# Splitting the transposing transfer of the quantized activations, with new orders on four queues, in an attention and FP4 feed-forward kernel

## The chip, the cores and the metric

The kernel runs on one core of a Trainium2 chip. A core has five engines with a queue each: TensorE (PE in the profile: matmuls, and PEld for their weight loads), VectorE (DVE), ScalarE (ACT), GpSimd (POOL) and SyncE (SP), which here issues nearly all the DMAs. Each engine works through its own queue in order; between engines only semaphores order the work. The metric is the device time of one launch in microseconds (us). Lower is better.

## The reference

The input x has 4 x 2048 rows of 512 numbers, ctx has 4 x 77 rows. Two residual blocks follow each other:

```python
x = x + attention(layernorm(x), ctx, ctx, mask)      # 16 heads of 32, 77 keys, bias on q, k, v, o
x = x + ffn(layernorm(x))

def fp4_quant_dequant(x):                            # blocks of 16 along the last axis
    scale = maximum(max(abs(xb)) / 6, 1e-12)
    return GRID[searchsorted(MID, abs(xb / scale))] * sign(xb) * scale

def fp4_linear(x, w):
    return einsum('bsk,nk->bsn', fp4_quant_dequant(x), fp4_quant_dequant(w))

h = silu(fp4_linear(x, w_gate)) * fp4_linear(x, w_up)     # 512 -> 1408, twice
ffn = fp4_linear(h, w_down)                               # 1408 -> 512
```

## The kernel before

The 8192 rows are 64 tiles of 128 rows. Values that go through TensorE are kept as two 16-bit halves, a high one (index HI) and a low one (LO), which together are close to fp32. Attention products take three products of halves (PRODUCTS), the quantized ones two (PAIRS: high with high, low with low).

A prologue (up to about 190 us) transposes and quantizes the weights and runs the first tiles between them. Then one function per engine, `step(e, d, f, a, b, n, m)`, is run for 60 steps by `tiles` (L308), most of them in a loop. One step works on seven tiles at once: m = s+4 is normed for the first time, n = s+3 is in scores and softmax, b = s+2 in the weighted values, a = s+1 in the output projection, second norm and quantization of x, f = s in the gate and up products, d = s-1 in the quantization of h, e = s-2 in the down product. A tail (L1004, L1369, L1883, L568) finishes the last tiles.

The order inside a step is written out by hand for every engine, and a wait at the head of a queue holds all that is behind it:

- TensorE, `step` at L910: `queries(n)`; `clear_scores`; gate/up chunk 0 of f; `scores(n)`; `projection(a)`; `down(e)`; chunk 1; `weighted_values(b)`; chunks 2 and 3. A chunk (`gate_up_chunk`, L846) is 16 matmuls of 352 columns. Chunks 0, 1 and 3 share PSUM banks 0 and 1, so chunk 1 waits for `h_chunk(f, 0)`, chunk 3 for `h_chunk(f, 1)` and chunk 0 for the chunk 3 of the tile before. Chunk 0 also waits for the transposed x, `xqT_loaded` (L920).
- VectorE, `step` at L1688, 34 instructions. `top`, `scale_h`, `row_top`, `row_inverse`, `divide`, `snap`, `rescale_h` and `half_rest` quantize h (128 x 1408), the same names with `xj` quantize x (128 x 512); `maximum` is the row maximum of half the scores, `h_chunk` multiplies a chunk's silu with its up product, `probabilities_low`, `half_low`, `half_rest` make low halves, `tile_out` adds the down product.
- ScalarE, `step` at L1224: the mask, both normalisations (`normed`, `normed_second`), `exponentials_first` (8 of the 16 heads, after `maximum(n, 0)`) and `exponentials_second` (the other 8, after `maximum(n, 1)`), the four `silu_chunk`, the codes of the quantization and the high halves (`xq_high`, `h_high`, `o_high`, `probabilities_high`). Exp and silu use different tables, so two table loads fall in a step.
- GpSimd, `step` at L705: `x_bias(a)` (adds the output bias to the residual), `first_rstd`, `h_scale`, `second_rstd`, `h_back_scale`. The change leaves it alone.
- SP, `step` at L468: loads and stores, and six transposing DMAs a step: normed x, probabilities of either half of the heads (pair 0 and 1), quantized x, attention output, quantized h. `after` (L394) is a wait.

`xq_transposed(a)` (L441) waits for the low half of x, the last to be made, and for all the gate and up products of the tile before (whose copy it overwrites), and then sends both halves in one transfer. In a chunk the loops are

```python
for kc in range(KC):
    for i, j in PAIRS:
        for which, ps in ((0, gate_ps[c]), (1, up_ps[c])):
            ins = pe.matmul(ps[:, 0:CW], left[:, i, kc, :], wguT[:, which, j, kc, cols], ...)
```

Of the kernel before, what the change touches and what calls it, by code (L numbers as in the profile page):

```python
# [73 lines left out]
def xattn_fp4_ffn_kernel(nc, x, ctx, mask, wq, bq, wk, bk, wv, bv, wo, bo, w_gate, w_up, w_down, out):  # L74
# [5 lines left out]
    KC = D // P  # L80
# [34 lines left out]
    with ExitStack() as es:  # L115
# [99 lines left out]
        for size in (w_size, w_size, c_size, k_size, v_size, w_size):  # L215
# [17 lines left out]
         xnT_loaded, oT_loaded, xqT_loaded, pT0_loaded, pT1_loaded, hT_loaded, hT_late_loaded, waits_passed) = (  # L233
# [3 lines left out]
                 "xnT_loaded oT_loaded xqT_loaded pT0_loaded pT1_loaded hT_loaded hT_late_loaded waits_passed").split())  # L237
# [11 lines left out]
        (gu_ps, silu_done, h_done, h_val, h_coded, h_ready, h_hi, h_lo,  # L249
         down_done, out_ready, dve_step, pool_step) = (sem(n) for n in (  # L250
             "gu_ps silu_done h_done h_val h_coded h_ready h_hi h_lo "
# [68 lines left out]
        def _(sp):  # L320
# [120 lines left out]
            def xq_transposed(a):  # L441
# [26 lines left out]
            def step(n, j, values=None, keys=None):  # L468
                e, d, f, a, b, m = (existing(n + ahead) for ahead in (-5, -4, -3, -2, -1, 1))
                n = existing(n)  # L470
                if e is not None:
                    load_x1(e)
                if m is not None:
                    if existing(m + 1) is not None:
                        load_x(m + 1)
                    normed_transposed(m)
                if keys is not None:
                    after(s_ps, GH * n + GH)
                    load_keys(keys)
                if n is not None and existing(n + 1) is not None:  # L480
                    if keys is not None:
                        after(k_loaded, 16 * (keys + 1))
                    load_mask(n + 1, j + 1 if keys is None else 0)
                if a is not None:
                    store_x1(a)
                    if existing(a + 1) is not None:
                        load_residual(a + 1)
                if e is not None:
                    store_out(e)
                if values is not None:  # L490
                    after(pv_done, 2 * n)
                    load_values(values)
                if n is not None:
                    probabilities(n, 0)
                if a is not None:
                    xq_transposed(a)
                if b is not None:
                    o_transposed(b)
                if d is not None:
                    h_transposed(d)  # L500
                if n is not None:
                    if values is not None:
                        after(v_loaded, V_LOADS * (values + 1))
                    probabilities(n, 1)
# [265 lines left out]
        def _(pe):  # L770
# [139 lines left out]
            def step(e, d, f, a, b, n, m):  # L910
                if n is not None:
                    at_least(pe, x1_done, n - 2)
                    queries(n, range(GROUPS))
                    if d is not None:
                        pe.wait_ge(h_done, d * CHUNKS + 3)
                    if a is not None:
                        pe.wait_ge(o_ready, a + 1)
                    clear_scores()
                if f is not None:
                    pe.wait_ge(xqT_loaded, 16 * f + 16)  # L920
                    at_least(pe, h_done, f * CHUNKS)
                    gate_up_chunk(xqT, 0)
# [68 lines left out]
            pe.wait_ge(xqT_loaded, 16)  # L991
            gate_up_chunk(xqT, 0)
# [17 lines left out]
            pe.wait_ge(xqT_loaded, 16 * TILES - 32)  # L1010
            gate_up_chunk(xqT, 0)
# [12 lines left out]
            pe.wait_ge(xqT_loaded, 16 * TILES - 16)  # L1024
            gate_up_chunk(xqT, 0)
# [27 lines left out]
        def _(act):  # L1053
# [165 lines left out]
            def xq_high(a):  # L1219
                act.wait_ge(xq_ready, a + 1)  # L1220
                at_least(act, xqT_loaded, 16 * a)
                act.activation(xq_h[:, HI], xq, ACT.Copy, scale=1.0 / SPLIT).then_inc(xq_hi, 1)

            def step(e, d, f, a, b, n, m):  # L1224
                if n is not None:
                    q_high(n)
                    masked(n)
                if m is not None:
                    normed(m)
                    normed_high(m)  # L1230
                if d is not None:
                    h_codes(d)
                if f is not None:
                    silu_chunk(f, 0)
                if n is not None:
                    exponentials_first(n)
                    exponentials_second(n, range(2))
                    probabilities_high(n, 0)
                    exponentials_second(n, range(2, GROUPS))
                    probabilities_again(n, 0)  # L1240
                if a is not None:
                    normed_second(a)
                if f is not None:
                    silu_chunk(f, 1)
                if a is not None:
                    x_codes(a)
                if n is not None:
                    probabilities_high(n, 1)
                if b is not None:
                    o_high(b)  # L1250
                if f is not None:
                    silu_chunk(f, 2)
                if a is not None:
                    xq_high(a)
                if n is not None:
                    probabilities_again(n, 1)
                if d is not None:
                    h_high(d)
                if f is not None:
                    silu_chunk(f, 3)  # L1260
# [140 lines left out]
        def _(dve):  # L1401
# [286 lines left out]
            def step(e, d, f, a, b, n, m):  # L1688
# [4 lines left out]
                if m is not None:  # L1693
                    first_norm(m)
                if d is not None:
                    top(hj)
                if m is not None:
                    first_norm_end(m)
# [4 lines left out]
                if n is not None:  # L1703
                    q_low(n)
                if d is not None:
                    divide(hj)
                if m is not None:
                    half_low(xn_h, xn, xn_hi, xn_lo, m)
                if n is not None:
                    maximum(n, 0)  # L1710
                    maximum(n, 1)
                if a is not None:
                    residual(a)
                    second_norm(a)
                    second_norm_end(a)
                if f is not None:
                    h_chunk(f, 0)
# [3 lines left out]
                if n is not None:  # L1721
                    probabilities_low(n, 0)
                if e is not None:
                    tile_out(e)
# [5 lines left out]
                if f is not None:  # L1730
                    h_chunk(f, 1)
                if b is not None:
                    sums_inverse(b)
                    normalised(b)
                if a is not None:
                    snap(xj)
                    rescale(xj)
                if n is not None:
                    probabilities_low(n, 1)
# [4 lines left out]
                if a is not None:  # L1744
                    half_rest(xq_h, xq, xq_hi, xq_lo, a)
                if d is not None:
                    half_rest(h_h, hq, h_hi, h_lo, d)
                if f is not None:
                    h_chunk(f, 3)
# [233 lines left out]
```

## Time and profile before

| | |
|---|---|
| device time, median of 3 runs | 1689.21 us (1687.62 to 1690.19) |
| the profiled execution | 1687.9 us |
| its span in the trace | 1686.1 us |
| TensorE busy | 1458.9 us, 87% of the span |
| VectorE busy | 1488.0 us, 88% |
| ScalarE busy | 1263.8 us, 75% |
| GpSimd busy | 393.8 us, 23% |
| mean busy share of the 16 DMA engines by queue q1 | 70.3% |
| TensorE clock | full from about 216 us to 1605 us |

The span is what the trace covers; the device time lies 1.8 us above it. Two engines are busy for almost nine tenths of the span, and a third for three quarters. Busy shares alone don't say which of them sets the time: each stands idle a little in each step, and what counts is what it waits for then. Matmuls overlap in the pipeline, so the start of one group to the start of the next is the better measure of TensorE's time. The steady part repeats almost exactly from step to step.

### The profile page before, as it was taken

The numbers are of one execution on the slowest core, as the hardware profiler recorded it, in microseconds if no ns is written. First come the engines' busy times: TensorE is split into PE (matmuls) and PEld (weight loads), VectorE is DVE, ScalarE is ACT, GpSimd is POOL, SyncE is SP. The second block draws the span as 40 slices with busy tenths as digits, with TensorE's granted clock in tenths as the row PEclk, the third lists the DMA queues.
The fourth block names the chain that finished last, engine by engine and source line by source line (L and its number), as shares of the span: only waits on it lengthen the run. The fifth ranks groups of instructions, "written<-read, shape, count | busy, mean of one in ns | idle before, by whom it ended". The sixth has DMA issues, their size and how long they took to land.

```text
span 1686.1 us, 43867 instructions
## 1 busy us (share of the span) xinstructions
PE 1458.9 (87%) x15235; PEld 936.0 (56%) x15300; DVE 1488.0 (88%) x2436; ACT 1263.8 (75%) x2415; POOL 393.8 (23%) x635
## 2 busy tenths in 40 slices
PE   3655799999999999999999999999999999999686
PEld 3343455665556555566555666556665566655443
DVE  5799699999999999999999999999999999999775
ACT  4666677788777887778877788777787777887531
POOL 5232222222222222222222122221212212122120
PEclk7876899999999999999999999999999999999999
DMA  7545687777786777777777767787777777677624
GB/s 250 198 127 121 120 167 167 160 162 176 165 179 160 162 173 172 168 158 160 174 178 172 157 160 167 173 173 156 166 169 177 173 159 161 161 178 163 141 74 95
DMA packets 718018, 272.71 MB, mean 162 GB/s; under 512 B 667578, under 2 KB 669526, under 8 KB 717982
## 3 DMA queue, kind: packets, MB, share of 16 engines
q1 hardware_dynamic: 716814, 272.06, 70.3%
q10 hardware_dynamic: 1168, 0.20, 0.1%
q8 instruction: 19, 0.31, 0.1%
q14 instruction: 17, 0.14, 0.0%
HBM read 73.75 MB, written 34.86 MB: 64 GB/s over the span
## 4 chain that ended last, share of the span: by engine, by line
DVE 37%; ACT 33%; issue 18%; DMA 4%; PE 3%; another core or an unknown queue 1%; DVEq 1%; ACTq 1%; SPq 1%; POOL 0%; POOLq 0%
ACT probs L1147 12%; DVE h_room L1495 7%; DVE h_sc L1459 6%; ACT h_room L1213 5%; ACT p_h L1170 5%; ACT L1147 5%; DVE h_room L1648 4%; ACT silu_g L1141 3%; DVE h_sc L1491 3%; ACT q_room L1205 3%; DVE x_sc L1459 3%; DVE q_room L1628 3%; DVE ln_stats L1612 2%; PE psum L777 2%
## 5 line engine op out<-in xcount | busy, mean ns | idle before, releaser
L851 PE MATMUL psum<-wguT,t_room 128*128 128x352 f16 x4096 | 647.5, 314 | 94.5 <-DMA t_room<-halves 78.5
L851 PEld LDWEIGHTS psum<-wguT,t_room 128*128 128x128 f16 x4096 | 392.5, 98 | 318.5 <-issue 86.7
L777 PE MATMUL psum<-wdT,ph_room 128*128 128x512 f16 x1408 | 317.6, 382 | 8.5 <-DMA ph_room<-h_room 4.3
L1147 ACT ACTIVATE probs<-psum,neg_max 128x77 f32<-128x77 f32 x1024 | 234.8, 350 | 4.9 <-DVE neg_max L1654 4.2
L777 PEld LDWEIGHTS psum<-wdT,ph_room 128*128 128x128 f16 x1408 | 138.3, 98 | 177.4 <-issue 9.4
L686 POOL TENSOR_TENSOR io_room<-io_room,bo_all 128x512 f32<-128x512 f32 x64 | 82.6, 1290 | 595.9 <-DVE h_room L1648 568.7
L777 PE MATMUL psum<-t_room,wqT 128*128 128x128 bf16 x3072 | 198.4, 221 | 0.0
L777 PEld LDWEIGHTS psum<-t_room,wqT 128*128 128x128 bf16 x3072 | 187.8, 99 | 3.0
L777 PE MATMUL psum<-woT,t_room 128*128 128x512 bf16 x704 | 166.5, 386 | 12.2 <-issue 10.1
L1141 ACT ACTIVATE silu_g<-psum,w_back 128x352 f32<-128x352 f32 x256 | 139.7, 546 | 21.6 <-PE psum L851 20.7
L1065 ACT ACTIVATE h_code<-h_room 128x1408 f16<-128x1408 bf16 (+2 forms) x94 | 107.6, 1151 | 62.1 <-DVE h_room L1495 62.1
L1187 ACT ACTIVATE io_room<-io_room,ln_shift,ln_rstd 128x512 f32<-128x512 f32 x64 | 52.2, 815 | 128.7 <-POOL ln_shift L676 128.7
L1648 DVE TENSOR_TENSOR h_room<-psum,silu_g 128x352 f32<-128x352 f32 x256 | 132.9, 519 | 12.8 <-ACT silu_g L1141 12.6
L1411 DVE SCALAR_TENSOR_TENSOR h_room<-h_room 128x1408 f16<-128x1408 f16 x64 | 104.0, 1625 | 26.0 <-ACT h_room L1213 26.0
L676 POOL TENSOR_SCALAR ln_shift<-ln_mean_var,ln_rstd 128x1 f32<-128x1 f32 x128 | 117.6, 919 | 12.6
L777 PEld LDWEIGHTS psum<-woT,t_room 128*128 128x128 bf16 x768 | 71.0, 99 | 85.2 <-issue 6.3
L672 POOL TENSOR_TENSOR ln_var_eps<-ln_mean_var,eps 128x1 f32<-128x1 f32 x128 | 25.0, 196 | 395.7 <-DVE ln_mean_var L1678 338.3
L1406 DVE TENSOR_TENSOR p_h<-probs,p_h 128x624 bf16<-128x624 f32 x128 | 103.9, 812 | 15.2 <-ACT p_h L1164 15.1
L1506 DVE TENSOR_TENSOR h_room<-h_code,h_sc 128x1408 f32<-128x1408 f16 x64 | 104.0, 1625 | 6.8 <-DVE h_code L1502 0.5
L1176 ACT CAST t_room<-psum 128x512 bf16<-128x512 f32 x64 | 37.5, 586 | 89.2 <-PE psum L777 89.2
L1495 DVE SCALAR_TENSOR_TENSOR h_room<-h_room,h_sc 128x1408 f32<-128x1408 f32 x64 | 103.2, 1612 | 0.1
L1459 DVE TENSOR_REDUCE h_sc<-h_room 128x88 f32<-128x1408 f32 x64 | 102.6, 1603 | 0.1
(135 smaller groups left out, 2295.8 us busy)
## 6 DMA issues: line engine op xcount, KB each, us to landing
io_room<-in_x_dram SPq DMA_DIRECT2D x128, 256.0 KB, 2.9
x_scratch<-x_new SPq DMA_DIRECT2D x64, 256.0 KB, 2.1
x_cur<-x_scratch SPq DMA_DIRECT2D x64, 256.0 KB, 2.7
out_dram<-io_room SPq DMA_DIRECT2D x64, 256.0 KB, 2.0
t_room<-halves SPq DMA_TRANSPOSE x192, 3.4
raw<-in_L_ffn_w_down_dram SPq DMA_DIRECT2D x4, 704.0 KB, 6.8
raw<-in_L_ffn_w_gate_dram SPq DMA_DIRECT2D x11, 256.0 KB, 2.6
raw<-in_L_ffn_w_up_dram SPq DMA_DIRECT2D x11, 256.0 KB, 2.9
```

Of the source, the lines that this page charges most:

```text
L676: own.did(pool.tensor_scalar(shift, mean_var[:, 0:1], rstd, -1.0, ALU.mult, ALU.mult), done, value)
L777: ins = pe.matmul(dst, left(i), right(j), start=first and n == 0, stop=last and n == len(terms) - 1)
L851: ins = pe.matmul(ps[:, 0:CW], left[:, i, kc, :], wguT[:, which, j, kc, cols], start=(kc == 0 and i == HI), stop=(kc == KC - 1 and i == LO))
L1065: act.activation(dst, truncated(val), ACT.Copy, scale=CODE_SCALE).then_inc(done, 1)
L1141: act.activation(silu_g[:, c % 2, :], gate_ps[c][:, 0:CW], ACT.Silu, scale=w_back[:, GATE_UP:GATE_UP + 1]).then_inc(silu_done, 1)
L1147: ins = act.activation(probs[:, h, 0:KEYS], score_ps[:, r, g, :], ACT.Exp, bias=neg_max[:, h:h + 1])
L1406: return own.did(dve.tensor_tensor(dst, ps, high, ALU.subtract), signal, value)
L1411: return own.did(dve.scalar_tensor_tensor(dst, high, 1.0 - SPLIT, whole, ALU.mult, ALU.add), signal, value)
L1459: step_of(job, dve.tensor_reduce(job.sc[:, 0, 0:job.nb], blocks(job.src), AX_X, ALU.max, apply_absolute_value=True))
L1495: step_of(job, dve.scalar_tensor_tensor(blocks(job.val), blocks(job.src), job.gain * TIES_DOWN, spread(job.sc, 2, job.nb), ALU.mult, ALU.m ...
L1506: step_of(job, dve.tensor_tensor(blocks(job.res), blocks(job.code), spread(job.sc, row, job.nb), ALU.mult), job.done)
L1648: own.did(dve.tensor_tensor(h[:, c * CW:(c + 1) * CW], up_ps[c][:, 0:CW], silu_g[:, c % 2, :], ALU.mult), h_done, f * CHUNKS + (c + 1))
```

## The change

A new semaphore pair: `xqh_loaded` for the high half of the transposed x, `gu_hi` for "all high products of a tile's four chunks are done". `xq_transposed` becomes two transfers. The high one waits for the high half and `gu_hi`, the low one for what the whole one waited for. In a chunk, the loop over the halves moves outside the loop over kc, so 8 high products come first and 8 low ones after them, and in chunk 0 the low ones have their own wait. The number of matmuls is the same. VectorE, ScalarE and SP get new orders inside `step`; the order of TensorE's groups, GpSimd, the prologue and the tail stay, apart from the two-part transfer and wait.

```diff
+            def xq_high_transposed(a):
+                after(xq_hi, a + 1)
+                after(gu_hi, a)
+                transposed(xqT[:, HI], xq_h[:, HI], xqh_loaded)
+
+            def xq_low_transposed(a):
                 after(xq_lo, a + 1)
                 after(gu_ps, a * CHUNKS)
-                transposed(xqT.rearrange("p s k t -> p (s k) t"), xq_h.rearrange("p s d -> p (s d)"), xqT_loaded)
+                transposed(xqT[:, LO], xq_h[:, LO], xqT_loaded)
...
-            def gate_up_chunk(left, c):
+            def gate_up_chunk(left, c, f=None):
                 cols = slice(c * CW, (c + 1) * CW)
-                for kc in range(KC):
-                    for i, j in PAIRS:
+                for i, j in PAIRS:
+                    if f is not None:
+                        pe.wait_ge(xqh_loaded if i == HI else xqT_loaded, 16 * f + 16)
+                    for kc in range(KC):
...
+                    if i == HI and c == CHUNKS - 1:
+                        ins.then_inc(gu_hi, 1)
```

The orders inside a step, before and after (calls whose tile doesn't exist are left out at the ends):

```
SP before:  load_x1(e), load_x(m+1), normed_transposed(m), load_mask(n+1), store_x1(a),
            load_residual(a+1), store_out(e), probabilities(n,0), xq_transposed(a),
            o_transposed(b), h_transposed(d), probabilities(n,1)
SP after:   load_x(m+1), normed_transposed(m), load_mask(n+1), load_x1(e), load_residual(a+1),
            xq_high_transposed(a), xq_low_transposed(a), o_transposed(b), store_out(e),
            h_transposed(d), store_x1(a), probabilities(n,1), probabilities(n,0)

ScalarE before: q_high, masked, normed, normed_high, h_codes, silu 0, exps first,
            exps second (2 groups), p_high 0, exps second (2 groups), p_again 0, normed_second,
            silu 1, x_codes, p_high 1, o_high, silu 2, xq_high, p_again 1, h_high, silu 3
ScalarE after:  q_high, masked, normed, silu 0, normed_high, exps first, h_codes,
            exps second (all), normed_second, p_high 1, silu 1, x_codes, p_high 0, p_again 1,
            o_high, xq_high, silu 2, silu 3, h_high, p_again 0

VectorE before: first_norm, top h, first_norm_end, scale_h, row_top, row_inverse, q_low,
            divide h, half_low xn, maximum 0, maximum 1, residual, second_norm, second_norm_end,
            h_chunk 0, snap h, rescale_h, p_low 0, tile_out, top x, scale, inverse, divide x,
            h_chunk 1, sums_inverse, normalised, snap x, rescale x, p_low 1, half_low o,
            h_chunk 2, half_rest x, half_rest h, h_chunk 3
VectorE after:  first_norm, first_norm_end, q_low, top h, maximum 0, scale_h, row_top,
            row_inverse, divide h, residual, half_low xn, second_norm, second_norm_end,
            maximum 1, h_chunk 0, snap h, rescale_h, top x, scale, inverse, divide x,
            sums_inverse, normalised, h_chunk 1, tile_out, snap x, rescale x, p_low 0,
            half_low o, h_chunk 2, half_rest x, p_low 1, h_chunk 3, half_rest h
```

## Rows read from the trace of the kernel before

**Rows 1.** Waits, 400 to 1500 us (engine, line, released by: total, times, longest).

```profile
PE psum L851 <- DMA t_room<-halves: 61.9, 47, 1.7
DVE x_sc L1459 <- ACT q_room L1205: 33.2, 47, 0.7
DVE h_room L1411 <- ACT h_room L1213: 15.8, 48, 0.3
DVE p_h L1406 <- ACT p_h L1164: 10.6, 47, 0.3
```

**Rows 2.** Grouped instructions, 400 to 1500 us (busy, mean ns | idle before): `residual`.

```profile
L1670 DVE TENSOR_TENSOR x_new<-psum,io_room 128x512 f32<-128x512 f32 x47 | 32.5, 692 | 5.3
```

**Rows 3.** Timeline of VectorE (start, us, instruction): `first_norm` in steps 2 and 59.

```profile
215.11 0.69 DVE L1612 BATCH_NORM_STATS2 ln_stats<-io_room 128x6 f32<-128x512 f32 x1
1545.70 0.68 DVE L1612 BATCH_NORM_STATS2 ln_stats<-io_room 128x6 f32<-128x512 f32 x1
```

**Rows 4.** Timeline of VectorE in one steady step.

```profile
915.35 0.68 DVE L1612 BATCH_NORM_STATS2 ln_stats<-io_room 128x6 f32<-128x512 f32 x1
915.95 1.60 DVE L1459 TENSOR_REDUCE h_sc<-h_room 128x88 f32<-128x1408 f32 x1
...
921.47 1.50 DVE L1654 TENSOR_REDUCE neg_max<-psum 128x8 f32<-128x616 f32 x2
...
925.75 1.62 DVE L1506 TENSOR_TENSOR h_room<-h_code,h_sc 128x1408 f32<-128x1408 f16 x1
...
936.72 1.63 DVE L1411 SCALAR_TENSOR_TENSOR h_room<-h_room 128x1408 f16<-128x1408 f16 x1 [0.33 <-ACT h_room L1213]
```

**Rows 5.** Timeline of ScalarE in the same step.

```profile
924.12 2.70 ACT L1147 ACTIVATE probs<-psum,neg_max 128x77 f32<-128x77 f32 x12
...
928.90 0.83 ACT L1205 ACTIVATE q_room<-x_new,ln_shift,ln_rstd 128x512 f32<-128x512 f32 x1
...
935.31 1.38 ACT L1213 ACTIVATE h_room<-h_room 128x1408 f16<-128x1408 f32 x1
936.59 0.54 ACT L1141 ACTIVATE silu_g<-psum,w_back 128x352 f32<-128x352 f32 x1
```

**Rows 6.** Timeline of TensorE in the same step.

```profile
916.71 2.56 PE L851 MATMUL psum<-wguT,t_room 128*128 128x352 f16 x16 [1.30 <-DMA t_room<-halves]
919.57 0.61 PE L892 MATMUL psum<-k_cur,t_room 32*128 32x77 bf16 x48 [0.30 <-DVE t_room L1406]
...
922.71 4.91 PE L777 MATMUL psum<-wdT,ph_room 128*128 128x512 f16 x22
...
930.66 4.93 PE L851 MATMUL psum<-wguT,t_room 128*128 128x352 f16 x32
...
938.45 0.31 PE L881 MATMUL psum<-zeros_b 32*128 32x308 bf16 x4
```

**Rows 7.** Timeline of SP's queue; x2 is quantized x and attention output.

```profile
936.62 2.66 SPq L405 DMA_TRANSPOSE t_room<-halves  x2
939.53 2.94 SPq L405 DMA_TRANSPOSE ph_room<-h_room  x1
```

**Rows 8.** DMA issues by tile on the page: median us from issue to landing.

```profile
t_room<-halves SPq DMA_TRANSPOSE x192, 3.4
...
ph_room<-p_h SPq DMA_TRANSPOSE x128, 4.3
...
ph_room<-h_room SPq DMA_TRANSPOSE x64, 4.5
```

**Rows 9.** Timeline, all engines: GpSimd beside VectorE, steady step first, then tail.

```profile
915.61 1.27 POOL L686 TENSOR_TENSOR io_room<-io_room,bo_all 128x512 f32<-128x512 f32 x1 [9.62 <-DVE h_room L1648]
...
925.78 1.73 POOL L676 TENSOR_SCALAR ln_shift<-ln_mean_var,ln_rstd 128x1 f32<-128x1 f32 x1
...
1614.55 1.26 POOL L686 TENSOR_TENSOR io_room<-io_room,bo_all 128x512 f32<-128x512 f32 x1 [2.04 <-DMA io_room<-in_x_dram]
1614.71 1.65 DVE L1495 SCALAR_TENSOR_TENSOR q_room<-q_room,x_sc 128x512 f32<-128x512 f32 x1
```

More of the change, by code:

```diff
@@ L470, in step @@
                 n = existing(n)
-                if e is not None:
-                    load_x1(e)
+                if m is not None and existing(m + 1) is not None:
+                    load_x(m + 1)
                 if m is not None:
-                    if existing(m + 1) is not None:
-                        load_x(m + 1)
                     normed_transposed(m)
@@ L483, in step @@
                     load_mask(n + 1, j + 1 if keys is None else 0)
+                if e is not None:
+                    load_x1(e)
+                if a is not None and existing(a + 1) is not None:
+                    load_residual(a + 1)
+                if a is not None:
+                    xq_high_transposed(a)
+                if a is not None:
+                    xq_low_transposed(a)
+                if b is not None:
+                    o_transposed(b)
+                if e is not None:
+                    store_out(e)
+                if d is not None:
+                    h_transposed(d)
                 if a is not None:
                     store_x1(a)
[L486 to L489, printed above, removed]
                 if values is not None:
@@ L493, in step @@
                 if n is not None:
[L494 to L500, printed above, removed]
+                    probabilities(n, 1)
                 if n is not None:
@@ L503, in step @@
                         after(v_loaded, V_LOADS * (values + 1))
-                    probabilities(n, 1)
+                    probabilities(n, 0)
             gate_up_rows(1)
@@ L1220, in xq_high @@
                 act.wait_ge(xq_ready, a + 1)
+                at_least(act, xqh_loaded, 16 * a)
                 at_least(act, xqT_loaded, 16 * a)
@@ L1247, in step @@
                 if n is not None:
-                    probabilities_high(n, 1)
+                    probabilities_high(n, 0)
+                    probabilities_again(n, 1)
                 if b is not None:
                     o_high(b)
+                if a is not None:
+                    xq_high(a)
                 if f is not None:
                     silu_chunk(f, 2)
[L1253 to L1256, printed above, removed]
+                    silu_chunk(f, 3)
                 if d is not None:
                     h_high(d)
-                if f is not None:
-                    silu_chunk(f, 3)
+                if n is not None:
+                    probabilities_again(n, 0)
             act.wait_ge(kv_stored, 32)
@@ L1694, in step @@
                     first_norm(m)
+                    first_norm_end(m)
+                if n is not None:
+                    q_low(n)
                 if d is not None:
                     top(hj)
-                if m is not None:
-                    first_norm_end(m)
+                if n is not None:
+                    maximum(n, 0)
                 if d is not None:
@@ L1702, in step @@
                     row_inverse(hj, d)
-                if n is not None:
-                    q_low(n)
-                if d is not None:
                     divide(hj)
+                if a is not None:
+                    residual(a)
                 if m is not None:
                     half_low(xn_h, xn, xn_hi, xn_lo, m)
-                if n is not None:
-                    maximum(n, 0)
-                    maximum(n, 1)
                 if a is not None:
-                    residual(a)
                     second_norm(a)
                     second_norm_end(a)
+                if n is not None:
+                    maximum(n, 1)
                 if f is not None:
@@ L1720, in step @@
                     rescale_h(hj, d)
[L1721 to L1724, printed above, removed]
                 if a is not None:
@@ L1729, in step @@
                     divide(xj)
-                if f is not None:
-                    h_chunk(f, 1)
                 if b is not None:
@@ L1734, in step @@
                     normalised(b)
+                if f is not None:
+                    h_chunk(f, 1)
+                if e is not None:
+                    tile_out(e)
                 if a is not None:
@@ L1745, in step @@
                     half_rest(xq_h, xq, xq_hi, xq_lo, a)
+                if n is not None:
+                    probabilities_low(n, 1)
+                if f is not None:
+                    h_chunk(f, 3)
                 if d is not None:
                     half_rest(h_h, hq, h_hi, h_lo, d)
-                if f is not None:
-                    h_chunk(f, 3)
                 own.restart()
```

38 lines of the change are left out of this document (19 added, 19 removed).

## The prediction

> **What bounds the kernel now.** The views were read in this order: the engines' shares (above), the waits of the steady part, the timeline of one step engine by engine, SP's queue, and GpSimd beside VectorE. All times in us.
>
> The step first. `first_norm` starts at 215.11 in step 2 and at 1545.70 in step 59 [rows 3]: 57 steps in 1330.59, so a step is 23.34. About 59 of the 60 steps run like this; the time of the kernel is 59 steps plus prologue and tail, which keep their orders. Whatever the change brings is 59 times what it takes off 23.34.
>
> Now what each engine waits for. TensorE stops once a step for the transposed x, 61.9/47 = 1.32 [rows 1], and 0.30 ahead of the scores [rows 6]. Without these a step would be 21.7 of TensorE's work. VectorE stops four times: for the normalised x1 (33.2/47 = 0.71), for the high half of h (0.33), for the high half of the probabilities (0.23) [rows 1], ahead of `residual` (5.3/47 = 0.11) [rows 2]. That is 1.38. A stop costs a little more than it shows: `top h` starts 0.60 behind `first_norm`, which lasts 0.68 [rows 4], so an instruction whose inputs are ready starts 0.08 before the end of the one in front, and each of the four stops gives that up (0.32). VectorE's own work is 23.34 - 1.38 - 0.32 = 21.64 a step.
>
> So two engines have floors of 21.7 and 21.6, and the step takes 23.34. No engine is full: they take turns. VectorE waits for ScalarE at places where ScalarE has just waited for VectorE, and TensorE waits for x, which is VectorE's low half plus a transfer. The transfer is issued at 936.62 [rows 7] and takes 3.4 to land [rows 8]: 940.0, where TensorE, done with its clears at 938.76 [rows 6], starts chunk 0. That is the change's target, but the order of VectorE and ScalarE must give too, as taking 1.3 from TensorE alone would meet their ring.
>
> **The change part by part.** I place VectorE's 34 instructions in the new order with the distances between starts that the timeline of the old step shows [rows 4] (34 starts, the first and the last but one among them) and set t = 0 at `first_norm`, and ask at each wait whether the other engine is there.
>
> *VectorE's sum.* An instruction that needs the one directly before it starts about 0.02 to 0.04 after its end in place of 0.08 before. Ten neighbours of that kind are in the old order, eleven in the new one (`first_norm_end` and `divide h` come directly behind what they need, `second_norm` no longer does). One more costs 0.1: floor 21.64 + 0.1 = 21.74; placed one by one it comes to 21.8, which I use. Main stations: `q_low` 0.8, `top h` 1.4, `maximum 0` 2.9, `divide h` 4.9, `residual` 6.5, `maximum 1` 8.5, `h_chunk 0` 9.2, `rescale_h` 10.3, `top x` 11.9, `h_chunk 1` 14.7, `half_rest x` 18.5, `h_chunk 3` 19.8, `half_rest h` 20.3 to 21.9.
>
> That row has a page against it: the Trainium skill, VectorE: DVE Perf Modes, "The DRAIN you can't avoid", says that VectorE empties its pipeline between operations and that a semaphore after each costs nothing extra. By it the extra neighbour would be free and the floor 21.7. The trace disagrees by the 0.60 against 0.68 above [rows 4].
>
> *ScalarE against it.* `maximum 1` ends at 9.3. Then 8 exponentials at 0.21 (12 take 2.70, the last one 0.35 of it [rows 5]) = 1.7, `normed_second` 0.83 [rows 5]: 11.9, with 0.1 for the hand-overs. VectorE wants `top x` at 11.87. So the largest stop of today (0.71) shrinks to some 0.05 to 0.1. Before it ScalarE has slack of some 0.5: its mask, norm, silu 0, table load, 8 exponentials and `h_codes` end at about 8.8. After it silu 1 ends at 14.3 (`h_chunk 1` at 14.7), `xq_high` at 17.5 (`half_rest x` at 18.5), silu 2 at 18.0 (`h_chunk 2` at 18.1, the narrowest), silu 3 at 18.5, and `h_high` (1.38 [rows 5]) at 19.8, against `half_rest h` at 20.3. ScalarE still loads two tables a step, one ahead of silu 1, one ahead of the exponentials.
>
> *TensorE against it.* `h_chunk 3` ends at t = -1.5, `h_chunk 0` at 9.8, `h_chunk 1` at 15.2. Chunk 0 starts at -0.7, its successor (scores) 2.4 later, the down product 3.0 after that at 4.7 (2.86 less the 0.30 stop, then 3.14 [rows 6]), chunk 1 at 9.8, chunk 3 at 15.4, end 17.8; queries and clears take 3.3 (938.76 less 935.43, where chunks 2 and 3 end [rows 6]): chunk 0 at 21.1. Scores end at 2.5, `maximum 0` wants them at 2.9: slack 0.4.
>
> *The two transfers.* The high half may go once `xq_high` (17.5) and chunk 3's high products (16.7) are done: issue 17.7. The low one needs `half_rest x` (19.2): issue 19.4. No half-size transfer is in the trace; the bounds for one are the whole one's 3.4 and, by the line through 4.3 for double the size [rows 8], 2.8 or a bit less. I take 2.9, as the line is the nearer guide. High lands at 20.6 (bounds 20.5 to 21.1) and is wanted at 21.1; low lands at 22.3 (22.2 to 22.8) and is wanted 8 matmuls after the start, at 22.3. At the late bound TensorE stops 0.5, mostly inside its slack of 0.4. So the 1.32 goes.
>
> *SP.* A whole transfer holds SP 1.33 (2.66 for two [rows 7]), so two halves cost SP 1.3 to 2.6, I take 1.8. Attention output follows at 20.4, `store_out` at 21.7. The transposed h comes 0.2 after `half_rest h`: issued at 0.3 of the next step, lands 4.5 later [rows 8] at 4.8, wanted at 4.7; chunk 1 waits for `h_chunk 0` anyway, so 0.2 is hidden. `store_x1`, now behind it, is issued at 3.3 and must land before `residual` at 6.5 (slack about 1). Both probability transfers follow: issued at 3.7 and 5.7, landing by 10.2, wanted by the weighted values at 12.2. Their new place costs nothing while that 2.0 of cover lasts. `normed_transposed` waits at SP's head till 8.0; behind it stand mask, x1 and residual loads, none wanted before 13. The loop order inside a chunk leaves the matmuls and weight loads as they are; one wait and one semaphore more cost between nothing and 0.1, beside TensorE's slack.
>
> *Sum.* 21.8 + 0.07 (`top x`) + 0.08 for other small hand-overs, loop ends and the four batch changes = 21.95. 23.34 - 21.95 = 1.39, times 59 = 82. In the tail, the weighted values of the last tile wait for both probability transfers; these used to end 8.7 after `half_rest h` and now 10.2, and the end of VectorE's step no longer trails it by 0.5: +1.9. Profiled execution 1687.9 - 82 + 1.9 = 1607.8; the median of the runs lies 1.3 above that execution: 1609.
>
> **The rivals.** *Part of the stops stay* (0.18). Five hand-overs above have covers of 0.1 to 0.5, all of one ring; if they miss by as much, some 0.5 stays: 22.5 a step, 49.6 saved, less 1.9: 1641. For it: several covers are as small as my errors. Against: most lie beside each other, not in a row.
>
> *GpSimd's part of the second norm is held* (0.08). Three small GpSimd instructions follow `second_norm_end`. The last took 1.73 when it began beside `rescale_h` (925.75) and ended 0.14 after it [rows 4, 9]. In the new order it would begin at 9.6, 0.7 ahead of `rescale_h` but just at `snap h`. If snap holds it into `rescale_h`, it ends at 12.0, `top x` starts at 13.0 instead of 11.9: 22.95 a step, saving 23 less 1.9: 1668.
>
> *`x_bias` gets in front of `half_rest h`, the slower side* (0.06). `x_bias` lasts 1.27 and is released by `h_chunk 3`, today behind everything [rows 9]. Now `half_rest h` follows `h_chunk 3`. In the tail a VectorE `divide x`, started beside an `x_bias` (1614.55 to 1615.81), took 1.65 and ended at 1616.36 [rows 9]: VectorE is held by GpSimd too. If the high half of h is ready when `h_chunk 3` ends, VectorE is first and nothing is lost but GpSimd's time. If it comes more than about 0.2 later, `x_bias` is first and `half_rest h` starts 1.3 to 1.5 late: 21.95 + 1.5 = 23.45 a step, +6.5 and the tail's 1.9: 1698. It decides where ScalarE's cover of 0.5 at `h_high` is used up. Against it: after a late start VectorE is behind and ScalarE ready the next time. The Trainium skill, SBUF — State Buffer, "SBUF: two separate sides", has this as a rule: the port pair of VectorE and GpSimd is an exclusive lock, and whichever starts first keeps it for its whole instruction. By that rule this rival hangs on who starts first, and the trace agrees (1.65).
>
> *The probability transfers come late* (0.03): if SP's transfers ran one after the other (4.5 + 4.3 + 4.3) in place of overlapping, the last would land at 13.4, after 12.2: 1.2 a step: 23.15, 1680 or so. Against it: two transfers were issued in 2.66 and TensorE had the first 3.4 after its issue [rows 7, 8].
>
> That the change does nothing (0.03) would need the 1.3 to come back elsewhere in full.
>
> **How the numbers follow.** Forecast 0.62, with 21.8 to 22.25 a step: 1600 to 1627. The others as given. Range 1597 to 1650: the lower end is VectorE's floor with no stop and no loss in the tail, the upper takes in most of the first rival and leaves out about 0.2. A change of 0.2% (3.4) is about what a measurement of this kernel can tell from none. Faster by more: 0.62 + 0.18 + 0.08 + 0.03 less a little for their edges, 0.89; within 0.2%: 0.04; slower: 0.07.
>
> **What would show it.** Right: steps of 21.8 to 22.2; no wait of gate/up matmuls for t_room over 0.3; VectorE's stop at L1459 for L1205 under 0.2; `half_rest h` without a stop; L676 never at 1.73. Wrong: a step over 22.5; a stop of VectorE at `half_rest h` beside `x_bias`; TensorE waiting for ph_room; SP late with `store_x1`.

## The result and the profile after

| | before | after |
|---|---|---|
| device time, median of 4 runs | 1689.32 us (1687.62 to 1690.19) | 1666.48 us (1664.87 to 1668.43) |
| ratio | | 0.9869, 95% interval 0.9855 to 0.9883 |
| span of the profiled execution | 1686.1 us | 1664.8 us |
| TensorE, VectorE, ScalarE, GpSimd busy | 87%, 88%, 75%, 23% | 88%, 89%, 75%, 28% |

The change makes the kernel 1.3% faster, 23 us. 80 us were forecast, and the range ended at 1650.

Where did the span's 21.3 us come from? Again the starts of `first_norm` in steps 2 and 59, now in the timeline of VectorE after (start, us, instruction):

```profile
217.77 0.68 DVE L1626 BATCH_NORM_STATS2 ln_stats<-io_room 128x6 f32<-128x512 f32 x1
...
1522.50 0.69 DVE L1626 BATCH_NORM_STATS2 ln_stats<-io_room 128x6 f32<-128x512 f32 x1
```

57 steps in 1304.73, against 1330.59 before [rows 3]: 25.9 saved, a mean step of 22.89 in place of 23.34. The steps begin 2.7 later than before. The change does not explain this lag: the prologue's first `first_norm` is already 2.3 late (81.63 against 79.29), in code that is the same, and in the run of e1 below, with the same prologue, the lag was gone (79.37). Over all the kernels traced here that start lies between 79.1 and 82.1. What follows step 59 is 1.9 longer. 25.9 - 2.7 - 1.9 = 21.3.

The mean hides two kinds of steps. Most take 22.3 to 22.9, and at each of the three changes of batch two steps or so take 24.1 to 25.5; before, every one of them took 23.26 to 23.35.

The main waits of VectorE, of TensorE and of SP's queue from 400 to 1500 us after the change (total, times, longest):

```profile
DVE io_room L1699 <- DMA x_cur<-x_scratch: 37.9, 47, 3.5
DVE inv_sum L1638 <- PE psum L877: 4.3, 3, 1.9
DVE neg_max L1668 <- PE psum L907: 1.2, 2, 0.6
```

```profile
PE psum L788 <- DMA ph_room<-h_room: 32.5, 46, 1.0
PE psum L864 <- DVE h_room L1662: 5.3, 6, 1.4
PE psum L877 <- DMA ph_room<-p_h: 4.2, 3, 1.8
```

```profile
SPq L398 <- ACT halves L1234: 200.4, 48, 4.7
SPq L398 <- DVE halves L1425: 8.8, 48, 0.3
```

Everything that bound the old step is gone: TensorE's wait for the transposed x, VectorE's stops for x1, the high half of h and the probabilities [rows 1]. A stop that wasn't there stands in their place: VectorE waits at L1699, `tile_out`, for the load of x1 (`x_cur`), 0.8 a step and up to 3.5. And TensorE now waits 0.7 for the transposed h. SP is not full: it stands idle 4.2 a step for the high half of x.

The chain that ended last says the same in one line of the page; before, it ran through VectorE (37%) and ScalarE (33%), with SP at 1%:

```profile
SPq 45%; DVE 19%; DMA 14%; issue 13%; PE 7%; ACT 2%; POOL 0%; DVEq 0%; ACTq 0%
SPq L405 36%; DMA x_cur<-x_scratch 9%; PE psum L788 3%; DVE p_h L1420 3%; PE psum L864 3%; DVE io_room L1699 3%; DVE halves L1425 3%; DVE halves L1420 2%; DMA ph_room<-h_room 2%; SPq L414 2%; SPq L418 1%; SPq L429 1%; SPq L463 1%; DVE h_roo
```

Here is SP's queue over one step, from the timeline after:

```profile
903.53 4.21 SPq L405 DMA_TRANSPOSE t_room<-halves  x3
907.99 0.37 SPq L463 DMA_DIRECT2D out_dram<-io_room  x1
908.61 2.81 SPq L405 DMA_TRANSPOSE ph_room<-h_room  x1
911.67 0.37 SPq L418 DMA_DIRECT2D x_scratch<-x_new  x1
912.38 4.50 SPq L405 DMA_TRANSPOSE ph_room<-p_h  x2
917.48 0.39 SPq L414 DMA_DIRECT2D io_room<-in_x_dram  x1
918.13 1.25 SPq L405 DMA_TRANSPOSE t_room<-halves  x1
919.63 0.36 SPq L429 DMA_DIRECT2D mask_raw<-in_mask_1x1xSxS_bk_dram  x1
920.47 0.34 SPq L410 DMA_DIRECT2D x_cur<-x_scratch  x1
921.13 0.33 SPq L475 DMA_DIRECT2D io_room<-in_x_dram  x1
```

Its idle stretch lies ahead of this list. From the high half of x (903.53) to x1's load (920.47) SP issues one thing after another; in a usual step its only wait there is some 0.2 for the low half. The load lands 2.6 later, and that is when VectorE goes on, in its timeline:

```profile
922.20 0.51 DVE L1662 TENSOR_TENSOR h_room<-psum,silu_g 128x352 f32<-128x352 f32 x1
923.11 0.75 DVE L1699 SCALAR_TENSOR_TENSOR io_room<-psum,h_unscale,x_cur 128x512 f32<-128x512 f32 x1 [0.40 <-DMA x_cur<-x_scratch]
```

Behind `tile_out` stand `snap` and `rescale` of x. Their result is what `xq_high` and `half_rest` need, and these two are what SP waits for at the start of the list above. That closes a ring: transposed x (two halves), transposed attention output, output store, transposed h, x1 store, two probabilities, x load, normed x, mask, x1 load on SP; the load's landing; `tile_out`, quantized x, its halves; transposed x. The turn shown takes 22.3 (the x1 load before this one was issued at 898.16). Any wait of SP in it is added: at a change of batch SP stands for the keys' load ahead of the mask (up to 2.7 before and 1.9 here), and issues four value loads and waits for them between the probabilities.

### The profile page after: what moved, and what is told of

Read it like the earlier page. It is cut to its first block, busy times and chain, and to the rows that moved or that the text cites. A ratio compares the mean times of both kernels' runs of the same rounds, so it can differ in the third digit from the quotient of the medians.

```text
span 1664.8 us, 44178 instructions
## 1 busy us (share of the span) xinstructions
PE 1472.4 (88%) x15235; PEld 931.6 (56%) x15300; DVE 1487.9 (89%) x2436; ACT 1243.6 (75%) x2415; POOL 468.6 (28%) x635
## 4 chain that ended last, share of the span: by engine, by line
SPq 45%; DVE 19%; DMA 14%; issue 13%; PE 7%; ACT 2%; POOL 0%; DVEq 0%; ACTq 0%
SPq L405 36%; DMA x_cur<-x_scratch 9%; PE psum L788 3%; DVE p_h L1420 3%; PE psum L864 3%; DVE io_room L1699 3%; DVE halves L1425 3%; DVE halves L1420 2%; DMA ph_room<-h_room 2%; SPq L414 2%; SPq L418 1%; SPq L429 1%; SPq L463 1%; DVE h_room L1509 1%; SPq L398 1%
## 5 line engine op out<-in xcount | busy, mean ns | idle before, releaser
L788 PEld LDWEIGHTS psum<-wdT,ph_room 128*128 128x128 f16 x1408 | 133.9, 98 | 234.5 <-DMA ph_room<-h_room 71.1
L697 POOL TENSOR_TENSOR io_room<-io_room,bo_all 128x512 f32<-128x512 f32 x64 | 152.1, 2376 | 292.5 <-DVE h_room L1662 265.8
L703 POOL TENSOR_SCALAR h_sc<-h_sc 128x88 f32<-128x88 f32 x64 | 106.3, 1661 | 215.7 <-DVE h_sc L1505 215.7
L1152 ACT ACTIVATE silu_g<-psum,w_back 128x352 f32<-128x352 f32 x256 | 134.5, 544 | 26.6 <-PE psum L864 25.7
L709 POOL TENSOR_TENSOR h_unscale<-h_sc,out_back 128x1 f32<-128x1 f32 x64 | 12.1, 189 | 398.1 <-remote 394.8
L1668 DVE TENSOR_REDUCE neg_max<-psum 128x8 f32<-128x616 f32 x128 | 99.8, 781 | 3.3 <-PE psum L907 3.3
```

The source lines that it names most:

```text
L697: own.did(pool.tensor_tensor(xb, xb, bo_all[:], ALU.add), xb_ready, a + 1)
L703: own.did(pool.tensor_scalar(h_sc[:, 3, 0:h_top], h_sc[:, 1, 0:h_top], h_sc[:, 2, h_top:h_top + 1], H_GAIN * CODE_GAIN, ALU.mult, ALU.mult ...
L788: ins = pe.matmul(dst, left(i), right(j), start=first and n == 0, stop=last and n == len(terms) - 1)
L1152: act.activation(silu_g[:, c % 2, :], gate_ps[c][:, 0:CW], ACT.Silu, scale=w_back[:, GATE_UP:GATE_UP + 1]).then_inc(silu_done, 1)
```

## The experiments

The theory after this reading: SP's ring sets the step, by the place of one load. Rivals: GpSimd (its lock with VectorE and its second norm; the forecast's rival that gave 1668, close to the measured 1666), the transposed h, and SP's queue being full in any order.

**e1: x1's load first on SP.**

```diff
+                if e is not None:
+                    load_x1(e)
                 if m is not None and existing(m + 1) is not None:
                     load_x(m + 1)
...
-                if e is not None:
-                    load_x1(e)
                 if a is not None and existing(a + 1) is not None:
```

> The changed kernel, with one call moved: SP's load of x1 for the output stands at the head of SP's step again, ahead of the transposed normed x and the mask. Theory SP ring: in the changed kernel VectorE stops at the output addition for this load (0.4 to 0.5 us in a usual step, 3.5 at a batch change), because SP issues it about 17 us after the high half of quantized x became ready, and that half in turn waits for the output addition. With the load ahead the stop at that line goes, a step falls from about 22.4 to 21.9 and the batch changes cost less: 59 steps of 21.9 in place of a mean of 22.9 give about 1666 - 58 = 1608 us. Rival GpSimd theory (the lock between GpSimd and VectorE, and GpSimd's late second norm, set the step): nothing of that is touched, 1660 to 1668 us. Rival hT theory (TensorE's 0.6 us wait for the transposed h sets the step): 1660 to 1668 us.

Measured: 1619.75 (1616.1 to 1620.36), 0.9587 of the kernel before (0.9571 to 0.9603). That is 47 less than the change alone, where the theory said 58. Its steps take 21.8 to 22.1, the batch changes 23.0 to 24.0, for one step each. VectorE's waits, 400 to 1500 us, are down to

```profile
DVE inv_sum L1638 <- PE psum L877: 3.9, 3, 1.8
DVE neg_max L1668 <- PE psum L907: 0.5, 1, 0.5
```

The place of one 0.34 us issue was worth 2.8%. The rivals of GpSimd and of the transposed h are out: nothing of either was moved. TensorE's wait for the transposed h went with the ring, from 32.5 to

```profile
PE psum L788 <- DMA ph_room<-h_room: 5.5, 23, 0.5
```

**e2: the output addition later on VectorE.**

```diff
-                if e is not None:
-                    tile_out(e)
                 if a is not None:
                     snap(xj)
                     rescale(xj)
...
                 if a is not None:
                     half_rest(xq_h, xq, xq_hi, xq_lo, a)
+                if e is not None:
+                    tile_out(e)
                 if n is not None:
                     probabilities_low(n, 1)
```

> The changed kernel, with VectorE's output addition moved behind the rescaling of x and the low half of x; SP's order stays. Theory SP ring: the quantized x no longer waits for the late x1 load, so the ring is cut at its other end: a step of 21.9 to 22.1, 1608 to 1620 us. The x1 load now has 3 us more. Rival GpSimd or hT theory: 1660 to 1668 us, as the position of this one addition does not touch them.

Measured: 1614.54 (1612.84 to 1617.77), ratio 0.9561 (0.9545 to 0.9577), as the theory had it. SP's order is that of the change and x1 comes no earlier, but the addition that needs it now stands 3.4 later, behind all that the transposed x waits for. Nearly all steps take 21.93 or 21.94, and VectorE's only waits are

```profile
DVE inv_sum L1638 <- PE psum L877: 2.3, 3, 1.1
DVE neg_max L1668 <- PE psum L907: 0.2, 1, 0.2
```

Its median is the lowest of the study, 75 below the kernel before and 52 below the change, though its interval overlaps those of e1 and e7. Here VectorE's own work sets the step.

**e3: one transfer again, new orders kept.**

```diff
-                    xq_high_transposed(a)
-                if a is not None:
-                    xq_low_transposed(a)
+                    xq_transposed(a)     # both halves, behind xq_lo and gu_ps
...
-                        pe.wait_ge(xqh_loaded if i == HI else xqT_loaded, 16 * f + 16)
+                        pe.wait_ge(xqT_loaded, 16 * f + 16)
```

> The changed kernel with the quantized x transposed in one transfer again, behind its low half, and one wait in chunk 0; all new orders stay. Theory SP ring: SP saves one transposing issue (about 1.3 us) a step, but starts it behind the low half, about 1.6 us after the high half; the ring gets 0.2 to 0.4 longer and TensorE waits for the whole transfer: 1670 to 1690 us. If the split is what brought the gain (its own purpose), the time goes back to 1685 to 1690 us.

Measured: 1696.32 (1691.79 to 1700.31), ratio 1.0043 (1.0031 to 1.0055): slower than the kernel before. Both expectations missed: it is 6 above the theory's range and as much above the rival's, which had the gain come from the split. TensorE's wait for x is back, larger than it was, and VectorE's for x1's load has shrunk:

```profile
PE psum L863 <- DMA t_room<-halves: 75.6, 47, 3.4
DVE neg_max L1666 <- PE psum L906: 65.7, 47, 3.9
DVE io_room L1697 <- DMA x_cur<-x_scratch: 9.3, 6, 1.9
```

VectorE now waits 1.4 a step for the scores, which stand behind chunk 0 on TensorE. So in this kernel TensorE's wait, and no longer x1's load, holds the usual step, and with the new orders the split is worth 30. The theory had not priced that wait.

**e4: the split alone, old orders.** Against the kernel before:

```diff
-                    xq_transposed(a)
+                    xq_high_transposed(a)
+                    xq_low_transposed(a)
...
-                for kc in range(KC):
-                    for i, j in PAIRS:
+                for i, j in PAIRS:
+                    if f is not None:
+                        pe.wait_ge(xqh_loaded if i == HI else xqT_loaded, 16 * f + 16)
+                    for kc in range(KC):
```

> The kernel before with only the split: two transfers for quantized x, high products first in a chunk, two waits in chunk 0; all orders as before. Theory: the step before is a ring between VectorE and ScalarE of 23.34 us, TensorE's 1.3 us wait for x lies beside it, so the wait gets shorter and the step stays: 1685 to 1692 us. Rival: the wait is in the ring through the scores, then a step loses up to 0.5 us and the time falls to 1660 to 1675 us.

Measured: 1690.56 (1688.07 to 1692.27), ratio 1.0006 (0.9996 to 1.0015): no change, as the theory had it. Its steps take 23.36. TensorE's largest wait, 400 to 1500 us:

```profile
PE psum L905 <- DVE t_room L1416: 67.7, 47, 1.4
```

The 1.3 for the transposed x is gone and 1.4 for `q_low` (L1416, the low half of the queries) stands one group further on. VectorE's three stops for ScalarE are what they were (33.0, 16.9 and 9.9). The target of the change was a wait beside the path, and taking it away alone moves it. The four corners: old orders 1689 and 1691 without and with the split, new orders 1696 and 1666. Neither part makes the kernel faster alone; together they do.

**e5 and e6: one more small load on SP**, in the changed kernel and in e1.

```diff
         zeros_b = sb("zeros_b", [P, P], BF16)
+        mask_pad = sb("mask_pad", [P, KEYS], mask.dtype)
+        pad_loaded = sem("pad_loaded")
...
                     load_mask(n + 1, j + 1 if keys is None else 0)
+                    sp.dma_start(mask_pad[:], mask_t[0]).then_inc(pad_loaded, 16)
```

> The changed kernel with one more small load on SP in every step (the mask once more, 9.6 KB, into a tile nobody reads), between the mask's load and x1's. Theory SP ring: what lies between the transposed x and the x1 load is on the path, so each step gets longer by what SP needs for one such load, 0.5 to 0.65 us (issue 0.36 and the gap to the next): 60 x 0.6 = 35 us, 1666 to about 1700 us. If SP's queue is not in the ring: 1664 to 1668 us.

> The same extra load in the kernel with the x1 load at the head of SP's step. Theory: there SP stands idle for 3 to 4 us a step ahead of the quantized x, so the load costs nothing: 1617 to 1623 us, as without it. If SP's queue as a whole is full in any order: 1650 us or more.

Measured: 1732.8 (ratio 1.0272, 1.0247 to 1.0297) and 1668.13 (0.9877, 0.9851 to 0.9903). Both rose by more than forecast, e5 by 66 in place of 35, and e6, where nothing was to change, by 48. Taken alone this speaks for the rival of a full SP. But the profiles show something else that moved. The transposed h in e6 (the last column is the time to landing) and in e1:

```profile
ph_room<-h_room SPq DMA_TRANSPOSE x64, 5.3
```

```profile
ph_room<-h_room SPq DMA_TRANSPOSE x64, 4.5
```

An edit meant to add 0.4 on SP had made another transfer 0.8 slower. It had also put a tile of 77 bytes per partition in front of `h_room`, `ph_room`, `p_h` and most others.

**e9, e10 and e11: the load without the shift, the shift without the load.** e9 and e10 are e5 and e6 with `mask_pad` allocated last; e11 is e1 with the unused tile at the first place.

```diff
         w_sc = sb("w_sc", [P, 2, 4, HALF // FP4_BLOCK])
+        mask_pad = sb("mask_pad", [P, KEYS], mask.dtype)
```

> The extra small load of the run before, in the changed kernel, but with its 77-byte tile allocated behind all others, so that no other tile moves. In the run before (tile ahead of neg_max) the transposed h took 3.4 us to issue and 5.3 to land in place of 2.8 and 4.5, which the theory did not foresee. If the shifted tiles did that: 2.8 and 4.5 again, and the extra load costs its 0.45 to 0.65 us a step on SP, 1666 + 27 to 39 = 1693 to 1705 us. If the extra load itself does it (it fills a queue): 1725 to 1735 us as before.

> The same in the kernel with the x1 load first. SP ring theory with the layout as the cause of the surprise: the load is hidden in SP's idle stretch, 1617 to 1625 us. If the load itself slows the transposed h: 1660 to 1670 us.

> The kernel with the x1 load first, with an unused 77-byte tile allocated where the first extra-load run had it, and no load into it. If the shift of the tiles behind it is the cause, the transposed h takes 3.4 and 5.3 us and the time is that of the run with the load, 1660 to 1670 us; otherwise 1617 to 1622 us.

Measured: e9 1696.65 (ratio 1.0044, 1.0027 to 1.0061), e10 1620.65 (0.9593, 0.9577 to 0.9609), e11 1665.45 (0.9857, 0.9841 to 0.9874). All three go the theory's way. The load costs the changed kernel 0.0175 of 1689, 30 us or 0.5 a step; it costs e1 0.0006, 1 us. There x1's load stands ahead of the extra one, and SP's idle stretch before the quantized x only shrinks from 3.3 to 2.9 a step. With that the rival of a full SP is out too. VectorE's wait for x1's load in e9, against 37.9 in the changed kernel:

```profile
DVE io_room L1702 <- DMA x_cur<-x_scratch: 62.5, 47, 4.1
```

The shift alone costs e1 0.0270 of 1689, 46 us. The instructions of the transposed h in e11 and in e1, 560 to 900 us (ns min/median/max, first and last start):

```profile
L406 SPq DMA_TRANSPOSE ph_room<-h_room x15: 3412/3458/3519, 564.0 to 881.7; - x15
```

```profile
L405 SPq DMA_TRANSPOSE ph_room<-h_room x15: 2754/2848/2977, 572.0 to 879.8; - x15
```

How 0.6 on SP becomes 0.7 a step (22.6 in place of 21.9) is in part seen. `residual` on VectorE overwrites the x1 that `store_x1` stores, and `store_x1` stands behind the transposed h. In e1 it is issued 4.14 behind `first_norm`, and with 2.2 to land that is 0.15 before `residual`. In e11 VectorE waits 0.4 a step there:

```profile
DVE x_new L1685 <- DMA x_scratch<-x_new: 18.4, 48, 0.8
```

What makes up the rest of the 0.7 stays open.

**e7: both cuts.** e1's edit on SP and e2's on VectorE together.

```diff
+                if e is not None:
+                    load_x1(e)               # head of SP's step
...
+                if e is not None:
+                    tile_out(e)              # VectorE, behind half_rest of x
```

> Both cuts of the ring together, the x1 load first on SP and the output addition late on VectorE. Theory: either alone has cut the ring, VectorE's floor of 21.8 to 21.9 us a step is reached, so together they bring at most the batch changes: 1610 to 1616 us. If the ring had a second part that each left open: below 1605 us.

Measured: 1616.25 (1615.8 to 1619.28), ratio 0.9583 (0.9559 to 0.9607), not to be told from e1 or e2. One cut is enough.

**e8: GpSimd's bias addition set free**, in e2, to price the lock.

```diff
-                    if d is not None:
-                        pool.wait_ge(h_done, d * CHUNKS + CHUNKS)
                     x_bias(a)
```

> The kernel with the late output addition, with GpSimd's wait for the last chunk of h ahead of its bias addition taken away (the addition needs only the loaded residual). The addition then runs while VectorE is in the second half of its step, right behind the output addition. Lock theory: whatever VectorE starts then with two SBUF inputs waits for GpSimd, up to 1.3 us a step: 22.5 to 23.2 us a step, 1645 to 1690 us. If the lock costs VectorE nothing: 1612 to 1617 us.

Measured: 1657.07 (1656.64 to 1657.58), ratio 0.9818 (0.9796 to 0.9841): 43 more than e2, a step of 22.72 in place of 21.93. GpSimd and VectorE in the timeline of e8:

```profile
919.23 1.26 POOL L697 TENSOR_TENSOR io_room<-io_room,bo_all 128x512 f32<-128x512 f32 x1
```

```profile
919.58 2.40 DVE L1423 SCALAR_TENSOR_TENSOR h_room<-h_room 128x1408 f16<-128x1408 f16 x1
```

The addition started 0.35 ahead of `half_rest h`, which then took 2.40 in place of its 1.62: 0.78 more, and 22.72 - 21.93 = 0.79. So this rival of the forecast is a real mechanism with a real price. In the changed kernel its condition is met in two of the 60 steps, right behind the prologue; this is the first:

```profile
215.10 1.27 POOL L697 TENSOR_TENSOR io_room<-io_room,bo_all 128x512 f32<-128x512 f32 x1 [11.65 <-DVE h_room L1662]
```

```profile
215.47 2.38 DVE L1425 SCALAR_TENSOR_TENSOR h_room<-h_room 128x1408 f16<-128x1408 f16 x1 [0.45 <-ACT h_room L1224]
```

## Why the prediction missed

**What held.** The reading of the old step, two engines with floors near 21.7 and a ring between VectorE and ScalarE, fits e4: with the split alone the step stays at 23.36. VectorE's sum in the new order was put at 21.8, and e1, which keeps that order, has steps from 21.80 up. With hand-overs it was 21.95; e2 measures 21.93, but by another split of the terms: it has no stop left in a usual step, and its order is not the one that was added up. The stop at `top x` fell from 0.71 to under 0.1, since ScalarE's 8 exponentials and `normed_second` (916.81 to 919.34) ended just as `top x` started (919.38):

```profile
916.81 1.84 ACT L1158 ACTIVATE probs<-psum,neg_max 128x77 f32<-128x77 f32 x8 [0.75 <-DVE neg_max L1668]
918.48 0.86 ACT L1216 ACTIVATE q_room<-x_new,ln_shift,ln_rstd 128x512 f32<-128x512 f32 x1
```

```profile
919.38 0.69 DVE L1473 TENSOR_REDUCE x_sc<-q_room 128x32 f32<-128x512 f32 x1
```

The transposed x no longer stops TensorE; a half landed in 2.4 to 2.5, where I had taken 2.9 and bounded it at 2.8. The tail was put at 1.9 more, and what follows step 59 is 1.9 longer. The place is right: the last tile's weighted values start 2.3 later behind that step. That the number is met so closely is partly luck, as in e2, with the same tail, the stretch is 0.7 shorter than before.

**The step that failed** is the paragraph on SP, in two ways. Of the 59 between the forecast's span and the measured one, 54 lie in the 57 steps. First, its terms were too small. I put two half-size transfers at 1.8 on SP, though my own bounds went to 2.6: measured, a half holds SP as long as a whole one, 1.20 for the high half in the timeline after:

```profile
903.53 1.20 SPq L405 DMA_TRANSPOSE t_room<-halves  x1
```

I left a gap of 0.1 between SP's instructions where 0.3 stands, put the two probabilities at 4.0 where they take 4.5, and gave nothing to what SP does between steps (0.6 from the probabilities to the x load). Second, I never priced the cover of that load: the forecast gives neither its issue nor its landing, and says of it and its neighbours "none wanted before 13". Its own terms would have given both. The low half at 19.4 of the step before, the probabilities done at 7.7, the normed x at 8.0 and the mask make an issue at 9.9, 12.4 behind the low half; measured, 905.12 to 920.47, it is 15.35. x1 is wanted landed at 15.1, right behind `h_chunk 1`, which with 2.6 to land is an issue by 12.5. The cover was 2.6 and the error of the sum 3.0; the difference is VectorE's stop of 0.4 in the step shown. The forecast listed covers for x1's store (1) and the probabilities (2.0), and not for the load that had been moved from the head of SP's step to behind three transfers. That is the one move that cost the gain. The same error of SP's sum shows in the transposed h, forecast to be issued at 0.3 of the step and issued at 1.1, for which TensorE waits 0.7 (a sign of being wrong that the forecast had named), and in x1's store, whose cover of 1 shrank to 0.1 with hardly a wait.

Three smaller slips did no harm. The line through the two sizes gives 2.95 for half a transfer, not "2.8 or a bit less". The rows give 2.56 and 3.14 for chunk 0 and the stretch behind it on TensorE, where the sum has 2.4 and 3.0, so the down product wants the transposed h at 5.0 and not 4.7. And there are three batch changes, not four.

The range failed with it: it was built on VectorE's floor and on hand-overs between two engines, and took SP's queue for cover throughout.

**The rivals.** "Part of the stops stay" would have 22.5 a step; the typical step is that long, but for another reason, and the batch changes were priced at almost nothing: six steps or so take 1.5 to 3 more, 14 in all. In e2, with the ring cut, the three changes together cost under 3. "GpSimd's part of the second norm is held" gave 1668, next to the measured 1666, by accident: its last instruction took 0.60 and not 1.73, and had ended 0.8 before ScalarE came to `normed_second`:

```profile
917.09 0.60 POOL L687 TENSOR_SCALAR ln_shift<-ln_mean_var,ln_rstd 128x1 f32<-128x1 f32 x1
```

The forecast had named this row, L676 (here L687) at 1.73 or not, and it decides against the rival that the time alone would have confirmed. "`x_bias` in front" happened twice, in the first steps behind the prologue, where `half_rest h` took 2.38 and 2.71. In all other steps of the trace `half_rest h` took 1.61 to 1.64 and `x_bias` mostly 2.48, so GpSimd waited and not VectorE; e8 shows that the other order costs 0.78 a step. That an exclusive lock is held by whichever starts first is what the Trainium skill, SBUF — State Buffer, "SBUF: two separate sides" says, and both cases agree. "The probability transfers come late" did not happen outside the batch changes.

A dependent neighbour does cost about 0.1 here: in e2's step `scale` of x starts 0.03 behind the end of the `top` that it needs, while an instruction with its inputs ready starts 0.08 to 0.09 before the end of its predecessor. The Trainium skill, VectorE: DVE Perf Modes, "The DRAIN you can't avoid", says that in its test a semaphore after each operation cost nothing extra, and also that a next operation that is not held starts earlier. The forecast's 0.60 against 0.68 agrees with the second and does not speak against the first; only the dependent neighbours do.

## What to carry to other kernels

A queue that only issues transfers has a sum too: add up its instructions in their new order, with their gaps, exactly as for a compute engine, and for each load write down when it is wanted less its landing time. When an order is changed, ask of every engine what stands behind each wait: a load behind transfers that wait for a result, and that result behind the load's user, is a ring, and it is cut equally well at either end. A measured time that equals a rival's proves nothing for it until the row that the rival names has been read.

## What the runs showed of the hardware

- A transposing DMA holds SP's queue no shorter for half the size: 1.19 to 1.20 for 512 columns of 16-bit values, 1.23 to 1.25 for 1024, but 2.8 for 2816 (h). To landing the half takes 2.4 to 2.5 (after), the whole 3.4 (before).
- A tile of 77 bytes per partition put in front of others made the transposed h take 3.46 in place of 2.85 to issue and 5.3 in place of 4.5 to land, without any change of instructions, and the kernel 46 us slower (e11 against e1). The probabilities' transfer, whose tiles were shifted too, kept its 4.5 to 4.6. By how much the tiles really moved, which of them does it, and which offsets are slow, was not measured.
- Two probability transfers issued back to back take 4.5 to 4.7 on SP, with their gap, about 2.0 and 2.2 each (after); by themselves, in the kernel before, they took 1.9. What holds the queue longer is not shown.
- A GpSimd addition of 1.26 that starts 0.35 ahead of a VectorE instruction with two SBUF inputs adds 0.78 to it, nearly all of the 0.91 that is left of the addition then (e8); started 0.04 ahead, it added 1.1 (after, 238.8). With VectorE 0.26 ahead, the addition took 2.48.
